# Two of four indirect table stores moved within GpSimd's attention loop

### Which function is being tuned?

```python
h = h + attention(layernorm(h))          # 16 images, T = 256 tokens, D = 192
x2 = layernorm(h)                        # the second norm
probs = softmax(x2 @ gate_w + gate_b)    # 8 experts
topv, topi = top_k(probs, 2)
topv = topv / sum(topv)
h = h + sum_k topv[k] * expert[topi[k]](x2) + spectral part
```

### Which lines change?

GpSimd's four slot stores of an iteration (`for j in range(TJ): for k in range(2)`) no longer stand at the end of its iteration. The wait for the stores of the iteration before and the wait for the entries move to the front, with the two stores of `j = 0` behind them; the two of `j = 1` follow the second norm's root. In the drain the same order holds; in the last iteration only the stores are left.

```diff
+            def store_slots(j):
+                for k in range(2):
+                    pool.indirect_dma_start(
+                        out=tbl_dram, in_=entry[:, k, j], in_offset=None,
+                        out_offset=bass.IndirectOffsetOnAxis(ap=slot[:, k, j:j + 1], axis=0)
+                    ).then_inc(s["scattered"], 16)
+
             def emit(i, one, two, tail, choice):
+                if choice:
+                    if not fixed(i) or i >= 4:
+                        pool.wait_ge(s["scattered"], 64 * (i - 3))
+                    wait_apart(pool, s["rows_ready"], 3 * (i - 2))
+                    store_slots(0)
                 if tail:
                     rstd("rstd2_ready", i - 2, mv2, rstd2, "tail", 5 * (i - 2) + 4)
+                if choice:
+                    store_slots(1)
                 if one:
                     low_part(i, 0)
                     wait_apart(pool, s["high"], i + 1)
...
                     low_part(i, 1)
-                if choice:
-                    if not fixed(i) or i >= 4:
-                        pool.wait_ge(s["scattered"], 64 * (i - 3))
-                    wait_apart(pool, s["rows_ready"], 3 * (i - 2))
-                    for j in range(TJ):
-                        for k in range(2):
-                            pool.indirect_dma_start(
-                                out=tbl_dram, in_=entry[:, k, j], in_offset=None,
-                                out_offset=bass.IndirectOffsetOnAxis(ap=slot[:, k, j:j + 1], axis=0)
-                            ).then_inc(s["scattered"], 16)
             sched(pool, emit)
             pool.wait_ge(s["scattered"], 16 * 4 * B)
```

### What did one profiled run look like?

How to read it: one execution, slowest core, us unless ns; L and a number is a source line. 1 busy time by engine, 2 the same in 40 slices (tenths; PEclk the granted TensorE clock), 3 DMA queues, 4 the chain that set the end, 5 groups by cost and what they waited for, 6 DMA issues and landing times. The chain is left out here.

```text
span 899.5 us, 17136 instructions
## 1 busy us (share of the span) xinstructions
PE 715.8 (80%) x4943; PEld 663.1 (74%) x4944; DVE 500.2 (56%) x1474; ACT 438.2 (49%) x852; POOL 434.6 (48%) x456
## 2 busy tenths in 40 slices
PE   2437679988888888888898139999997899999960
PEld 1306468987777778788787139999997899999950
DVE  1145336765555555555653137888889665656520
ACT  1134246654454444555540027777775666565630
POOL 7770023443333344344432435777776666565543
PEclk9657859998888888888885559999998999999985
DMA  8940501211111111111100022333332243443337
GB/s 204 192 104 19 177 23 41 59 44 43 33 38 34 36 38 42 34 42 42 34 22 22 21 44 47 61 62 62 58 60 44 46 73 73 78 73 84 57 45 140
DMA packets 63713, 55.08 MB, mean 61 GB/s; under 512 B 24345, under 2 KB 55520, under 8 KB 63664
## 3 DMA queue, kind: packets, MB, share of 16 engines
q0 software_dynamic: 19840, 23.53, 15.6%
q1 hardware_dynamic: 39344, 27.76, 12.1%
q10 hardware_dynamic: 4480, 3.21, 1.1%
HBM read 32.52 MB, written 25.10 MB: 64 GB/s over the span
## 5 line engine op out<-in xcount | busy, mean ns | idle before, releaser
L1149 POOL DMA_INDIRECT result<-e_y,e_tag x78 | 138.5, 1776 | 93.8 <-DVE e_y L1479 81.9
L1208 PE MATMUL e_yp<-x_w2s,e_hh 128*128 x468 | 140.9, 368 | 2.0 <-DVE e_y L1479 2.0
L612 PE MATMUL a_ab<-a_values,a_masked 128*128 (+1 forms) x768 | 114.4, 298 | 29.3 <-DVE a_masked L873 29.3
L612 PEld LDWEIGHTS a_ab<-a_values,a_masked 128*128 128x128 f32 x768 | 108.3, 216 | 38.2 <-issue 37.5
L1472 DVE TENSOR_TENSOR e_hl<-e_hid,e_hh 128x512 fp32r<-128x512 f32 x117 | 80.3, 691 | 87.3 <-ACT e_hh L1274 85.5
L1266 ACT ACTIVATE e_hid<-e_hidden,e_b 128x256 f32<-128x256 f32 x234 | 101.3, 476 | 51.7 <-PE e_hidden L1195 37.0
L1209 PE MATMUL e_yp<-x_w2s,e_hl 128*128 x468 | 118.2, 252 | 0.0
L1274 ACT CAST e_hh<-e_hid 128x512 fp32r<-128x512 f32 x117 | 72.4, 621 | 62.0 <-PE e_yp L1209 58.8
L1137 POOL DMA_INDIRECT e_x<-x_dram,e_tag x78 | 82.5, 1058 | 39.0 <-issue 22.2
L1208 PEld LDWEIGHTS e_yp<-x_w2s,e_hh 128*128 128x128 f32 x468 | 88.8, 190 | 2.3 <-issue 2.2
L1209 PEld LDWEIGHTS e_yp<-x_w2s,e_hl 128*128 128x128 f32 x468 | 90.3, 193 | 0.0
(11 more groups left out here) (250 smaller groups left out, 1649.6 us busy)
## 6 DMA issues: line engine op xcount, KB each, us to landing
a_raw<-in_ew SPq DMA_DIRECT2D x16, 288.0 KB
x_w2s<-in_ew SPq DMA_DIRECT2D x8, 384.0 KB
x_w2s<-in_ew SPq DMA_DIRECT2D x16, 192.0 KB
h_dram<-x_w2s SPq DMA_DIRECT2D x8, 384.0 KB, 2.7
a_hb<-h_dram SPq DMA_DIRECT2D x16, 192.0 KB, 2.4
result<-a_hb SPq DMA_DIRECT2D x16, 192.0 KB, 2.0
x_dram<-a_att SPq DMA_DIRECT2D x16, 192.0 KB
spec_dram<-e_space ACTq DMA_DIRECT2D x16, 192.0 KB
```

The costliest lines, as they stand in the source:

```text
L612: last = pe.matmul(beside(o + r * VW), masked[n % 2][:, r], own_and_zeros.unsqueeze(1).broadcast_to([P, 2, 2, VW]), start=n == 0 and r == ...
L1149: pool.indirect_dma_start(out=out, in_=y[:, j], in_offset=None, out_offset=bass.IndirectOffsetOnAxis(ap=tag[:, i % 8, j, 0:1].bitcast(U32) ...
L1208: pe.matmul(Y[:, j, 0:2 * D], hh[:, f, c], w(f, 2 * D), start=f == 0, stop=False, skip_group_check=True)
```

### What were the times without the change?

| what | value |
|---|---|
| device time, median of 3 runs | 828.26 us (824.99 to 832.96) |
| span of the profiled execution | 899.5 us |
| TensorE matmul busy | 715.8 us (80%) |
| VectorE busy | 500.2 us (56%) |
| ScalarE busy | 438.2 us (49%) |
| GpSimd busy | 434.6 us (48%) |
| TensorE in 208 to 443 us of the span | 207.90 us busy, granted clock 0.86 |
| GpSimd in 208 to 443 us of the span | 93.67 us busy |
| the 64 slot stores, GpSimd | 63.1 us busy, 987 ns each, 178.9 to 508.2 us of the span |

### What was predicted before the run?

The attention loop was taken as bound by TensorE, busy 207.90 of 235 us at clock 0.86. Terms of -0.25 us and perhaps -1.5 us meant no measurable change: 828.0 us, range 823.5 to 832.5 us.

### Faster or slower?

The edit saved 1.1% of the run time.

The changed kernel takes 815.54 us (median of 12 runs, 812.28 to 818.25) against 824.95 us for the kernel before (12 runs, 817.65 to 832.96): ratio 0.9885, 95% interval 0.986 to 0.991, 9.4 us or 1.15% faster. A later comparison on another occasion gave 812.11 against 823.97 us, ratio 0.9848 (0.980 to 0.9895). Executions over 1.5% above the fastest of their kernel are left out of each ratio, so that it can differ a little from the quotient of the medians, which are over all. All four stores moved: two to the front of GpSimd's iteration, two behind the root; the title's "two of four" leaves the second pair out.

A forecast was written before the change was run, and what follows sets the result against it.

The forecast's parts named there:

- the wait for the stores: VectorE's last placement waited 0.25 us for a store to land; that wait goes, with perhaps 1.5 us of like loop waits.
- The first pair: Front of GpSimd's iteration: ends near 451.4 us, before the second norm's variance at 453.56 us; 2.2 us left, root not delayed.
- The second pair: Between the root and the low part of the features, 2.91 us apart: 2.56 us fit with 0.35 us to spare.
- A pair: Two GpSimd stores, each 0.97 us and a gap of 0.31 us: 2 x 1.28 = 2.56 us.
- The last wait in the drain: VectorE's last placement waited 0.25 us for a store; with stores 2.5 us earlier that wait goes.
- the danger: Loop: second pair overruns, delaying TensorE's transposes 0.7 us in 12 iterations, 8.4 us, 836.5 us; slower by over 1%: 0.05.

### Why was the prediction wrong?

The forecast was 828.0 us, with a range of 823.5 to 832.5 us and "no measurable change". The kernel takes 815.54 us, 9.4 us (1.15%) less than before. Of the 12.5 us between forecast and result, some 3 us are the starting point (828.26 us as the median of 3 runs, 824.95 us of 12); the rest is the gain.

**The main cause of the gain.** In the kernel before, VectorE's placement must not overwrite the table entries until GpSimd's four indirect stores of the image before have landed. Those stores stood at the end of GpSimd's iteration. In a second profiled execution of the kernel before, whose span of 821.8 us is close to the timed runs (loop iterations of 18.1 us), VectorE waited for them in 12 of 16 placements, 19.5 us in all, with the projection's sum and the second norm behind that wait. Waits of up to 1.4 us left the iteration at 18.1 us (in the changed kernel VectorE idles 1.16 us there for TensorE anyway). What exceeds that delays the norm, and TensorE with it. A wait of 3.8 us left TensorE standing for 2.0 us, and the iteration took 27.8 us, as the granted clock fell from 1.00 to 0.50 behind the gap; in the same kernel with GpSimd's loop written out, which takes the same time (ratio 0.9992), such a wait cost an iteration of 20.4 us and no clock. The changed kernel has no such wait, a granted clock of 1.00 all through the loop and iterations of 18.15 us. From first to last placement that is 267.0 us against 277.8 us, 9.7 of the 10.8 us in the one slow iteration, and against 272.3 us in the kernel with the loop written out, where the clock was up throughout. That the wait is the cause was shown by two buffers for entries and slots with the stores left in their old place: 813.3 against 825.5 us, ratio 0.9847, as good as the change; and the change and the two buffers together brought no more (811.9 us). Stores made some 2 us later made the kernel 5.3% slower.

**The step that failed: the wait for the stores, put at 0.25 us and "perhaps 1.5 us" in the loop.** It was read off an execution at the wrong pace. The prediction took a loop of 23 us iterations at a clock of 0.86 as the kernel's own, and found 1.6 us of waits in it. But that profiled execution spanned 899.5 us while the timed ones took 828.26 us; both numbers stood in the same table. 71 us too many over some 14 iterations is about 5 us in each (the second profile showed 23.9 against 18.1 us). The last store of one iteration ended at 444.06 us, 4.2 us before the placement's reciprocal started at 448.27 us, while a store took 1.8 us to land in the drain. In an iteration of 18.1 us that margin of 2.4 us is gone. The same trace even held a store that landed only 5.3 us after its instruction had ended (372.38 us to the reciprocal at 377.71 us), which shows as a wait of 0.94 us. The data to see it were there.

**What was counted too low besides: what a wait is worth.** The term was right in kind and the size was off, about 9 us instead of 1.5. Besides the pace, it left out that a gap of 1 to 2 us on TensorE can halve its clock for more than 10 us. Of this the Trainium skill, "TensorE: Matmul & The Clock Gate", Part 1, says that the throttled clock is the default state and activity releases it. The traces agree in the fall: 1.00 in the 18 us ahead of the gap, 0.50 from 320 to 334 us behind it. The clock rose again only at some 336 us, after 17 us in which TensorE worked without a pause.

**What was right.** In the loop the pairs fit. The first pair was to leave the root alone, with 2.2 us of room: the root was late by 0.36 us, as the first store starts 0.79 us after the entries are complete and the room shrinks with the iteration, but no one waited for it. The second pair was to fit with 0.35 us to spare ahead of the low parts: it did, with about 0.1 us. A pair was reckoned at 2.56 us and took 2.33 us. The last wait in the drain, 0.25 us, went. In the first iteration of the drain, which the prediction did not look at, the first pair delayed the root by 0.8 us and TensorE stood 3.23 instead of 2.42 us; two buffers with the stores left at the end have no such delay. What the stores' old place did to VectorE was the question not asked.

**What was named as the danger** (a pair that overruns its gap and makes it 836.5 us; 828.0 + 8.4 is 836.4) is real, but was not reached, and it was priced too low. With all four stores in front of the root the kernel took 925 us, with all four behind it 870 us. Two and two fits both gaps in the loop; two in front and two at the end is as good (812.5 against 812.1 us).

**Open.** The last store ahead of the tenth placement landed late in six traces: 4.4 to 5.3 us after its instruction had ended, in the kernel before as in those with half of the stores at the end or the entries moved, where other waits show 1.3 to 3.9 us. So it is no accident of one execution; in the kernel with the stores made later it landed after 1.8 us. Why, wasn't tried. Nor was why the first profiled execution stayed at 23 to 24 us in each iteration: its TensorE waited up to 2.7 us per iteration for a mask, not for a store, and VectorE's mask and a ScalarE instruction in turn waited up to 2.6 and 3.8 us for a releaser that the profile gives only as "remote". How many of the timed runs of before hold an iteration with a lowered clock can't be read from a time; their averaged clocks (0.878 to 0.902, against 0.899 to 0.909) and, in the first comparison, their wide spread (817.65 to 832.96 us against 812.28 to 818.25 us) fit that, but it is argued, not shown.

### What carries over to other kernels?

Compare the profiled execution's span with the timed median before taking margins from its rows: where it is 9% longer, every "it fits" and every "nobody waits" in it is to be redone at the shorter pace. When a transfer's issue is moved, ask who waits for it to land (here the engine that reuses its source), not only whom the issuing instruction delays. A wait in a loop fed by TensorE is not worth its own length. Here waits of up to 1.4 us cost nothing, 2.6 to 2.8 us cost some 1.2 us, and 3.8 us cost 2.2 us or, with the clock, 9.7 us; with the stores made later, each of six waits of 3.1 to 4.3 us cost 7.5 to 9.7 us. Where the wait stood behind the projection, one of 1.1 us cost 7 us. So look at how long a wait is before giving it a second buffer or an earlier store, and price what it leaves on TensorE.

### What did the runs show of the hardware?

- A gap of about 2 us on a TensorE that was otherwise busy left the granted clock at 1.00 in one execution (iteration 20.38 us) and took it to 0.50 in another (27.80 us). Gaps as short as 1.13 us (the entries moved behind the projection, iteration 25.23 us) and 1.27 us (the stores made later, 27.01 us) were followed by the slow clock too. Recurring gaps of 1.46 to 1.88 us took it down in 11 of 13 iterations: 925 us for a kernel of 825.
- An indirect store of 128 rows of 8 bytes was seen landed 1.3 to 3.9 us after its instruction had ended, and 4.4 to 5.3 us ahead of one placement in six traces. From issue to landing the 64 stores of the kernel before took 2.1 us at least, 2.7 us in the median and 5.3 us at most. The Trainium skill, "DMA: Bandwidth & Descriptors", Anatomy of one DMA — SWDGE (gpsimd) path, gives about 2 us as the fixed cost of a transfer; the first agrees, the last is more than twice that.
- A VectorE subtraction of 128x2 elements takes 0.14 us (L965, 16 times in the changed kernel). With all four stores behind the root it took 1.64 us in the median: in 13 of 16 iterations GpSimd's 128x576 subtraction of 1.42 us began at most 0.5 us after it, and in 12 of them VectorE's ended within 0.05 us of GpSimd's (at 274.9 us in the lines shown; the thirteenth ended 0.56 us behind). Where the two overlapped, VectorE's short instruction ended only with GpSimd's or behind it.
